# Projecting V of self-attention by whole groups of four heads in odd slots only

**Profile.** The page is one execution under the profiler, slowest core; times in us unless marked ns, Lnnn a source line. Parts: engine busy times, 40 slices in busy tenths (PEclk is TensorE's granted clock), DMA queues, the critical chain, the costliest instruction groups (busy, mean ns, idle before and its releaser), DMA issues.

```text
span 3375.2 us, 83605 instructions
## 1 busy us (share of the span) xinstructions
PE 3178.4 (94%) x26600; PEld 3012.3 (89%) x26600; DVE 2642.3 (78%) x6538; ACT 2450.4 (73%) x8339; POOL 2195.0 (65%) x2718
## 2 busy tenths in 40 slices
PE   6999999999999999999899999999899999999898
PEld 5888899998888899998888889999789889998886
DVE  5878888866788788875787878886678888886677
ACT  5777788844777788863777778873677778883455
POOL 5777667766777667766776767776666776776211
PEclk9999999999999999999999999999999999999999
DMA  2000000000000000000000000000100000000100
GB/s 94 13 12 12 7 20 14 20 7 24 20 12 6 12 14 20 14 14 12 32 6 12 12 8 20 20 14 0 37 13 6 12 13 14 20 14 13 70 13 13
DMA packets 20775, 60.46 MB, mean 18 GB/s; under 512 B 3120, under 2 KB 7216, under 8 KB 20528
## 3 DMA queue, kind: packets, MB, share of 16 engines
q1 hardware_dynamic: 18656, 55.75, 4.8%
q10 hardware_dynamic: 1872, 1.62, 0.2%
HBM read 55.26 MB, written 2.10 MB: 17 GB/s over the span
## 4 chain that ended last, share of the span: by engine, by line
PE 65%; DVE 14%; issue 9%; ACT 9%; POOL 3%; DMA 1%; DVEq 0%; ACTq 0%; POOLq 0%; SPq 0%
PE sc L512 7%; PE pj L237 5%; PE pt L495 5%; PE pj L239 5%; PE pj L238 5%; PE pv L485 3%; PE pv L237 3%; PE pv L238 3%; PE pv L239 3%; PE sc L237 3%; PE po L237 3%; PE pv L486 3%; PE po L238 2%; PE po L239 2%; PE sc L239 2%
## 5 line engine op out<-in xcount | busy, mean ns | idle before, releaser
L727 POOL TENSOR_TENSOR prob<-prob,rsum 128x512 f32<-128x512 f32 x512 | 535.3, 1046 | 421.1 <-DVE rsum L641 421.1
L581 ACT ACTIVATE prob<-sc,nmax 128x256 f32<-128x256 f32 x1024 | 477.4, 476 | 226.2 <-DVE nmax L636 226.0
L645 DVE TENSOR_TENSOR ptl<-pt,pth 128x512 fp32r<-128x512 f32 x512 | 352.8, 689 | 150.7 <-ACT pth L567 142.6
L636 DVE TENSOR_REDUCE nmax<-sc 128x2 f32<-128x512 f32 x512 | 351.1, 686 | 76.3 <-PE sc L512 68.4
L716 POOL TENSOR_TENSOR otl<-otr,oth 128x256 fp32r<-128x256 f32 x512 | 377.4, 737 | 40.2
L567 ACT ACTIVATE pth<-pt 128x512 fp32r<-128x512 f32 x512 | 306.5, 599 | 117.3 <-PE pt L495 110.1
L485 PE MATMUL pv<-pth,vhl 128*128 128x256 f32 x1024 | 302.6, 318 | 54.7 <-DVE otr L655 50.5
L1023 POOL TENSOR_TENSOR prob<-prob,rsum 128x308 f32<-128x308 f32 x256 | 179.0, 699 | 259.3 <-DVE rsum L962 257.0
L711 POOL TENSOR_TENSOR oth<-otr,ones 128x256 fp32r<-128x256 f32 x512 | 313.7, 613 | 49.6 <-DVE otr L655 47.2
L237 PE MATMUL pj<-hTh,w0h 128*128 128x256 f32 x1024 | 319.2, 312 | 19.9 <-POOL hTl L345 15.2
L495 PE MATMUL pt<-ident,prob 128*128 128x128 f32 x2048 | 312.5, 276 | 23.5 <-POOL prob L727 14.5
(11 more groups left out here) (256 smaller groups left out, 12840.1 us busy)
## 6 DMA issues: line engine op xcount, KB each, us to landing
staged<-in_wts SPq DMA_DIRECT2D x83, 512.0 KB, 3.5
landed<-in_wts SPq DMA_DIRECT2D x11, 512.0 KB, 6.2
out_y<-otr SPq DMA_DIRECT2D x8, 256.0 KB, 2.1
xres<-in_x SPq DMA_DIRECT2D x1, 1792.0 KB, 12.8
brow<-in_rows ACTq DMA_DIRECT2D x4, 384.0 KB, 3.6
prob<-in_wts SPq DMA_DIRECT2D x2, 512.0 KB, 3.6
prob<-in_ctx_t SPq DMA_DIRECT2D x1, 312.0 KB, 5.5
brow<-in_ctx_t SPq DMA_DIRECT2D x1, 312.0 KB, 6.4
```

The costliest lines, as they stand in the source:

```text
L581: last = act.activation(prob[:, j, q * S:(q + 1) * S], sc[j][:, q * S:(q + 1) * S], ACT.Exp, bias=nmax[:, j, q:q + 1], accum_out=psums[:, ...
L636: dve.tensor_reduce(nmax[:, j, 0:2], sc[j][:, :].rearrange("p (q k) -> p q k", q=2), AX.X, ALU.max, negate=True).then_inc(a_mx, 1)
L645: dve.tensor_tensor(ptl[:, j, :], pt[j][:, :], f(pth[:, j, :]), ALU.subtract).then_inc(a_pl, 1)
L727: pool.tensor_tensor(v, v, rsum[:, j, 0:2].unsqueeze(2).to_broadcast([P, 2, S]), ALU.mult).then_inc(a_nm, 1)
```

**Starting point.**

- median of 3 runs: 3377.46 us (3375.82 to 3378.63)
- profiled execution, own time: 3377.01 us
- its span: 3375.2 us
- TensorE matmul busy (PE): 3178.4 us, 94%
- VectorE (DVE): 2642.3 us, 78%
- ScalarE (ACT): 2450.4 us, 73%
- GpSimd (POOL): 2195.0 us, 65%
- granted TensorE clock, mean: 0.989

**Task.**

```python
h = _ln(x, ln1_g[i], ln1_b[i])
q, k, v = jnp.split(h @ w_qkv[i], 3, axis=-1)          # h: 8 x 256 x 256, inner 16*64
attn = softmax(einsum('bhqd,bhkd->bhqk', heads(q), heads(k)) * SCALE)
sa = einsum('bhqk,bhkd->bhqd', attn, heads(v)) @ w_sa_o[i] + b_sa_o[i]
x = sa + x
```

**Patch.** The tables that say which slot projects which V are replaced. An entry is slot: (group, tile), where tile None means both tiles. Before, slots 0, 1, 2 and 7 each project one tile (group 0's first tile already in slot 7 of the element before), and slots 3 and 5 a whole group; slots 4 and 6 project none. After, slots 1, 3, 5 and 7 each project a whole group and the even slots none. The matmuls are the same in number and shape. The evictions of `pv` to `vhl` become four of 128x512 for an element on either engine, in place of four of 128x256 and two of 128x512. The other constants number the uses of the bank.

```diff
-A_V = {0: (0, 1), 1: (1, 0), 2: (1, 1), 3: (2, None), 5: (3, None), 7: (0, 0)}
-A_VNTH = {0: 1, 1: 2, 2: 3, 3: 4, 5: 6, 7: 7}
-A_LN, A_LN_USE = 4, 5
-A_V_DONE = [1, 3, 4, 6]
-A_VUSES = 7
+A_V = {1: (1, None), 3: (2, None), 5: (3, None), 7: (0, None)}
+A_VNTH = {1: 1, 3: 2, 5: 4, 7: 5}
+A_LN, A_LN_USE = 4, 3
+A_V_DONE = [0, 1, 2, 4]
+A_VUSES = 5
```

**After the run.** The edit hardly moved the run time (+0.41%).

| | before | after |
|---|---|---|
| median | 3376.02 us (5 runs, 3375.63 to 3378.63) | 3390.04 us (5 runs, 3388.75 to 3394.58) |
| ratio to before | | 1.0041, 95% interval 1.0027 to 1.0056 |
| span of the profiled execution | 3375.2 us | 3388.9 us |
| PE busy | 3178.4 us | 3176.5 us |

The kernel is slower by 14 us: the direction that was forecast, and little more than a third of the size (38 us).

What follows compares the result with a forecast made beforehand. TensorE was taken to bound the kernel; slot pairs losing 0.48 to 0.69 us, 2 pairs x 32 elements, make 31 to 44 us, taken as 38. Predicted 3415 us, range 3398 to 3432.

Steps and rivals of the forecast that it cites:

- a chain that no V table touches: After the second head's transposes: ScalarE's high part 0.60 us, VectorE's low part 0.69, sum of the first head's halves 0.41.
- The rival by which emptied slots would fall to TensorE's busy time, 5.39 us: Slots 0 and 2 lack the wait, if layer-norm work causes it; a pair wins 0.17 us, near 3367 us; faster 0.07.
- the 50.5 us of this wait: TensorE's second product waiting for the first head's sum, whole trace; shared over 64 slots 4 and 6, 0.79 us each.
- The price of a filled slot: A one-tile slot that becomes full goes from 6.04 to 6.52 us, +0.48 us.
- the price of an emptied slot: A one-tile slot that becomes empty goes from 6.04 us to between 6.04 and 6.25, 0 to +0.21 us.
- the +0.21: Upper edge for an emptied slot: 6.25 us, read with slot 6's layer-norm work on ScalarE, which slots 0 and 2 lack.
- The prediction's pair price: One slot filled and one emptied together lose 0.48 to 0.69 us; 2 pairs x 32 elements make 31 to 44 us.
- The middle of the forecast: The loss taken from the range of 31 to 44 us over all pairs and elements: 38 us.

**Why the prediction had the direction and not the size.**

**The cause of the outcome.** The change is 14 us slower (3376.02 to 3390.04 us, ratio 1.0041) because slots 0 and 7 lose and slots 1 and 2 break even. In slot 7 the second tile of V finds no gap and makes the slot 0.48 us longer (6.04 to 6.52). Slot 0, which gives that tile up, stays at 6.03, since the chain over ScalarE and VectorE to the sum of the first head's halves (`otr`) holds TensorE there anyway: without V it waits 0.71 us for that sum. Slot 1 takes 0.35 us more and slot 2 gives 0.41 back. Moving group 0 alone cost 15.7 us; moving group 1 alone gained 3.3 us.

**What was right.** The prediction said that TensorE waits in a slot without V for the sum of the first head's halves, and that this wait comes from a chain that no V table touches, so that it would appear in slots 0 and 2 as it did in 4 and 6, which also have layer-norm work. Slot 0 shows it: 0.71 us of wait with no layer-norm work in the slot. Slot 2 shows it as soon as VectorE takes the residual sum (`xres`) earlier: 0.63 us. The rival by which emptied slots would fall to TensorE's busy time, 5.39 us, did not come about; the emptied slots take 5.94 and 6.03. The prediction also shared the 50.5 us of this wait over slots 4 and 6 alone, 0.79 us each; 18 of the 78 waits listed lie in other slots, and in the middle elements slot 4 waits 0.73 us and slot 6 0.63. Its sum did not use that figure.

**The price of a filled slot was right.** The prediction had +0.48 us and slot 7 measured +0.48. Six matmuls of V are 0.72 us, at 0.12 us from start to start. Against them stand 0.23 us of small delays that the one-tile slot had and the full one has not. PE timeline of before, slot 7 with one tile:

```profile
1021.34 0.28 PE L239 MATMUL pv<-w0h,hTl 128*128 128x256 f32 x1
1021.53 0.35 PE L485 MATMUL pv<-pth,vhl 128*128 128x256 f32 x1
...
1022.12 0.65 PE L495 MATMUL pt<-ident,prob 128*128 128x128 f32 x4
1022.70 0.38 PE L512 MATMUL sc<-qkh 64*128 64x256 f32 x2
```

and slot 5, a whole group:

```profile
1009.28 0.28 PE L239 MATMUL pv<-w0h,hTl 128*128 128x256 f32 x1
1009.40 0.28 PE L485 MATMUL pv<-pth,vhl 128*128 128x256 f32 x1
...
1009.88 0.60 PE L495 MATMUL pt<-ident,prob 128*128 128x128 f32 x4
1010.41 0.39 PE L512 MATMUL sc<-qkh 64*128 64x256 f32 x2
```

From the start of the last V matmul to the next slot's scores it is 1.36 us in slot 7 and 1.13 in slot 5. No idle time is printed in slot 7, because matmuls start 0.12 us apart and a row lasts 0.28 us, so that the row before covers a short wait. The weight loads show most of it: they are busy for 5.57 of 6.04 us with one tile (0.47 us not), for 6.22 of 6.52 with a group (0.30 us not). The Trainium skill, under "Identifying the Most-Contended Engine" in "Perfetto Trace Analysis", calls matmul busy time no good measure of how near TensorE is to its limit, and names the busy time of weight loads among the better ones. This trace agrees: matmuls are busy for all of 6.04 and all of 6.52 us.

**What failed: the price of an emptied slot.** The prediction took slots 0, 1, 2 and 7 as alike, read one of them (slot 7, 6.04 us), and put 0 to +0.21 us on each slot that loses its tile. Slot 0 came out by the lower edge, at -0.03; the +0.21, read from slot 6 with its layer-norm work, did not appear. Slot 2 came out at -0.41, outside the range. The prediction's pair price times 32 elements is 15 to 22 us for each pair of slots: slots 7 and 0 moved alone cost 15.7 us, but slots 1 and 2 alone gained 3.3, so there even the direction was wrong. Slot 2 had been 6.35 us long, not 6.04, because its output projection waits 0.33 us for VectorE's residual sum before V can start. There V was on the path, and without it the slot fell to the floor that the chain sets, 5.94. Taking the residual sum earlier in the kernel before showed that this wait and not V's place was the matter: slot 2 fell to 5.95 us with its tile of V still in it, and the kernel took 3367.91 us, 9.3 less. In the changed kernel the same edit left slot 2 at 5.95 us and elements 1 to 6 at 50.83 us (the time moved by 2.1 us, which lies in the first elements of the layers): there the wait for the residual sum lay inside the wait for `otr`.

**A smaller miss of the same kind.** Slot 1 had been 6.17 us, not 6.04, so filling it cost 0.35 and not 0.48. In it VectorE has the layer-norm statistics to take, ahead of the low part of the second head's probabilities; the stretch from the transposes to the second product is 1033.80 - 1031.17 = 2.63 us there and 1021.53 - 1019.10 = 2.43 in slot 7.

**The sum anew.** For an element: slot 0 -0.03, slot 1 +0.35, slot 2 -0.41, slot 7 +0.48, together +0.4 us. The middle of the forecast is 2 x (0.48 + 0.105) = 1.17 us; of the 0.78 us missing, 0.52 is slot 2, 0.13 slot 0 and 0.13 slot 1. Over the 24 middle elements the loss is 50.83 - 50.42 = 0.41 us each, 9.8 us in all. A layer's last element has no V in slot 7; group 0 of the next layer is projected at the end of the feed-forward part, and its second tile makes the stretch from there to the next layer 0.7 us longer, three times: 2.1 us. That leaves about 2 us of the 14, which lie in the first elements of the layers (259.9 to 263.7 us in sum, part of it given back at the start and the end of the kernel). These first elements also summed to 264.3 us when only the residual sum was moved and V was not touched, so the runs do not tie this rest to V, and it stays open.

**Not the reason.** The larger evictions are not seen to hold anything up: moving group 1 alone, which makes the eviction of slot 1 a whole one, cost nothing. Slot 0 follows the now whole eviction of slot 7, and in it VectorE's first maximum starts as long after the slot's first scores as before, 1.01 us (1023.71 - 1022.70 before, 1028.76 - 1027.75 after).

**What to carry to other kernels.**

In this pipeline, filler work (work that could stand in another slot as well) is free as far as it fits under the chain that the slot waits for, and costs what sticks out beyond: the first tile of V 0.03 us in slot 0, the second 0.48 us in slot 7. So it paid to spread it, one portion for each gap; read each slot's own gap before moving a portion in or out. Slots that run the same code are not alike where one of them starts or ends an accumulation: read the length of each slot that a change touches, not that of a neighbour. Two waits in one slot do not add when both run over the same stretch: taking the residual sum earlier shortened slot 2 by 0.40 us with V in it and by nothing without.

**What the hardware showed.**

Fp32r matmuls of 128x256 start every 0.12 us though each is listed with 0.28 us, so a wait of up to about 0.16 us on TensorE (an estimate, the difference of the two) leaves no idle time in the rows. In slot 0 before, the second product starts 0.27 us after the last V matmul (1027.38 to 1027.65), and no idle time is listed.

After a short wait the second matmul followed the first by 0.19 us (1027.65 to 1027.84) where it took 0.12 without one (1009.40 to 1009.52). From the first of the four products to the next scores that makes 1.08 us in slot 0 (1027.65 to 1028.73) and 1.01 in slot 5 (1009.40 to 1010.41). In slot 7 it is 1.17 (1021.53 to 1022.70); the further 0.09 falls in the transposes, and the rows do not show its cause. The granted clock is 1.00 in all three slots (the 2.4 GHz level).
